# Keys interleaved by head: one 96-row transfer per key block, stacked queries through DRAM, and three rotated tiles with POOL's low part first

## The chip, the cores and the metric

One Trainium2 chip, all 8 cores. Every core runs the same program on its own 256 of the 2048 tokens (token c, c + 8, c + 16, ...), with no exchange between cores: each one computes the keys and values of the whole sequence. The metric is device time in microseconds (us) of the slowest core. Engines: TensorE (PE), VectorE (DVE), ScalarE (ACT), GpSimd (POOL), SyncE (SP), which here only issues DMAs.

## The reference, cut to what matters

```python
q, k, v = (split_heads(x @ ternary(w).T) for w in (w_q, w_k, w_v))  # x: 1 x 2048 x 512, 16 heads of 32
q, k = rope(q, cos, sin), rope(k, cos, sin)       # [x1*cos - x2*sin, x1*sin + x2*cos], halves of 16
probs = softmax(where(causal, -inf, q @ k.T * 32 ** -0.5))
x = layernorm(x + (probs @ v) @ ternary(w_o).T)
gate, up = silu(x @ w_gate * s_gate), x @ w_up * s_up       # int8 weights, 512 -> 2048
x = layernorm(x + (gate * up) @ w_down * s_down)
```

ternary(w): per 128 inputs, the mean magnitude times -1, 0 or 1. All in float32.

## The kernel before

Float32 operands are kept as a high part (float32r) and a low part (value less high part), and a product is three matmuls. Channels lie on the 128 partitions. G = 4 groups of 4 heads (HG = 4, HD = 32 features); tokens in NB = 4 blocks of 512.

**Projections** (`project_program`). The 12 tiles of w_v, w_k, w_q are made ternary in turn: ACT magnitude and sign (L500, L501), PE mean (L386), DVE scale and mask (L627, L629), POOL product (L310), ACT high part (L505), DVE low part (L635). PE's products stand in `PRODUCTS`: v blocks 0 and 1, k 0, q, k 1, v 2, k 2, k 3, v 3, four of each, twelve matmuls of 512 columns (L401) or, for q, 256. Three PSUM banks go round: a product waits until the one three before it has been read, by ACT's value copy (L524) or by the cosine below. ACT's copies of v block 1 stand in its weight loop, two at n = 8 and two at n = 9.

A k or q product is rotated in a **turn** u: DVE swaps halves within each 32 rows (L650, into one PSUM bank), multiplies by the cosine into `rotated[u % 2]` (L658) and by the sine into `turned[u % 2]` (L666); POOL adds (L326); ACT makes the high part (L536, L530); POOL the low part (L340). The cosine waits until turn u - 2's high and low parts are done. POOL's program for each product is: add of this turn, then low part of the turn before. In the four query turns DVE also makes the low part of x block 2 (L640) between cosine and sine; ACT makes its high part (L516) in two halves behind its high parts of turns k(0,3) and q(0,0).

**Row maxima** stand beside these products: for each of 16 key strips and 4 groups PE multiplies 128 keys by the queries of 4 heads in `q_diag`, a block-diagonal tile (L443, L448), and DVE takes the running maximum (L674 copy, L678 max). Two pairs of PSUM banks alternate, so unit m waits for DVE to have taken unit m - 2. The first four units run inside product v(2,0); units go on through v 2, k 2, k 3 (four each) and v(3,1) (sixteen). `q_diag` is zeroed by ACT (L543, four of 1024 columns) and filled (L553). At the end PE turns the maxima (L459), DVE reduces and negates them (L684), PE turns them back (L467) and ACT and DVE place them in rows 96 to 99 (L578, L726).

SP stores each key block's high and low parts in DRAM (L249, L251) and loads them back as **stacked keys** (`load_keys`, L105): rows 0 to 31 high, 32 to 63 low, 64 to 95 high, heads side by side along the row, three DMAs a slot. The **stacked queries** (high, high, low) are put together in `q_diag` by ACT, DVE and POOL after the last maximum (L584, L723, L377).

**Attention** (`attention_program`): per group 16 strips in the order 0, 1, 15, 2, 14, ...: PE scores over 100 rows (L854), ACT exponential (L951), DVE sum (L975), PE values (L875). The first scores wait for stacked queries, and each block's first use for its slot. SP refills six slots as they come free (L799 to L803), with the feed-forward's weights between. **Feed-forward** follows.

## Time and profile before

| | |
|---|---|
| median of 3 runs | 339.95 us (339.24 to 341.2) |
| the profiled execution | 342.2 us |
| its span, slowest core (5) | 340.2 us; the eight cores 332.1 to 340.2 |
| PE busy | 282.7 us, 83% |
| DVE, ACT, POOL busy | 219.1, 141.7, 119.1 us |
| DMA | 37.07 MB, 40.7% of 16 engines' time on SP's queue |
| L340, low parts of keys (POOL) | 16 of 1287 ns |
| L326, adds (POOL) | 20 of 1174 ns |
| L658, cosine of keys (DVE) | 16 of 689 ns, 14.1 us idle before them for L340 |
| store of a key tile, issue to landing | 2.4 us |
| load of a third of a key slot | 9.7 us (xt slots), 13.6 us (wk_lo) |

Start times are microseconds from the first instruction of core 5 unless another core is named. In a row of a timeline the first number is the start, the second the duration (of all, where x2 or more are merged), and the bracket behind it gives the engine's idle time before the row and what ended it. "issue" there is time for which the profile shows no releaser. Matmuls overlap, so their durations add up to more than the time that passes. "x16" is a count.

### The profile page before, as it was taken

The numbers are of one execution on the slowest core, as the hardware profiler recorded it, in microseconds if no ns is written. First come the engines' busy times: TensorE is split into PE (matmuls) and PEld (weight loads), VectorE is DVE, ScalarE is ACT, GpSimd is POOL, SyncE is SP. The second block draws the span as 40 slices with busy tenths as digits, with TensorE's granted clock in tenths as the row PEclk, the third lists the DMA queues.
The fourth block names the chain that finished last, engine by engine and source line by source line (L and its number), as shares of the span: only waits on it lengthen the run. The fifth ranks groups of instructions, "written<-read, shape, count | busy, mean of one in ns | idle before, by whom it ended". The sixth has DMA issues, their size and how long they took to land. (4 is left out here: it accounts for less than half of the span.)

```text
span 340.2 us, 5332 instructions; the slowest of 8 cores (332.1 to 340.2 us)
## 1 busy us (share of the span) xinstructions
PE 282.7 (83%) x1988; PEld 213.0 (63%) x1988; DVE 219.1 (64%) x336; ACT 141.7 (42%) x231; POOL 119.1 (35%) x112
## 2 busy tenths in 40 slices
PE   0899979749669999898988899985999758999980
PEld 0376658646347776566766566763677448999970
DVE  0696667446478899777566799895599533551115
ACT  2874751147411110143774346664266044533320
POOL 2287374654650038455500430220401011442223
PEclk9999979999969999999997879999699795999997
DMA  6936521344323002239796629999900000000001
GB/s 86 308 131 132 179 69 56 154 129 122 121 80 138 0 17 79 108 112 237 257 214 158 157 68 235 229 217 212 254 31 2 0 0 0 2 1 2 0 2 62
DMA packets 17273, 37.07 MB, mean 109 GB/s; under 512 B 2144, under 2 KB 2656, under 8 KB 17120
## 3 DMA queue, kind: packets, MB, share of 16 engines
q1 hardware_dynamic: 17248, 36.73, 40.7%
q8 instruction: 16, 0.26, 0.3%
q14 instruction: 9, 0.07, 0.1%
HBM read 27.81 MB, written 8.91 MB: 108 GB/s over the span
## 5 line engine op out<-in xcount | busy, mean ns | idle before, releaser
L951 ACT ACTIVATE at_probs<-ps 128x1024 f32<-128x1024 f32 (+7 forms) x64 | 38.3, 624 | 31.8 <-PE ps L859 31.2
L975 DVE TENSOR_TENSOR at_acc<-at_probs,at_acc 128x960 f32<-128x960 f32 (+14 forms) x60 | 48.6, 809 | 4.6 <-ACT at_probs L951 0.9
L326 POOL TENSOR_TENSOR pj_rotated<-pj_rotated,pj_turned 128x512 f32<-128x512 f32 (+1 forms) x20 | 23.5, 1174 | 58.7 <-DVE pj_turned L666 58.7
L678 DVE TENSOR_TENSOR pj_run_max<-ps,pj_run_max 128x960 f32<-128x960 f32 (+14 forms) x60 | 39.9, 686 | 6.3 <-PE ps L448 5.6
L443 PE MATMUL ps<-q_diag,pj_k_hi 128*128 128x256 f32 (+8 forms) x100 | 29.1, 358 | 10.3 <-DVE pj_run_max L674 5.1
L401 PE MATMUL ps<-wv_hi,xt_hi 128*128 128x512 f32 x64 | 30.7, 479 | 3.5 <-ACT v_all L524 2.0
L536 ACT ACTIVATE pj_k_hi<-pj_rotated 128x512 fp32r<-128x512 f32 x16 | 10.1, 631 | 50.6 <-POOL pj_rotated L326 50.6
L401 PE MATMUL ps<-xt_hi,wk_hi 128*128 128x512 f32 x64 | 28.5, 446 | 2.8 <-issue 2.6
L443 PEld LDWEIGHTS ps<-q_diag,pj_k_hi 128*128 128x128 f32 x100 | 18.9, 193 | 17.7 <-DVE pj_run_max L678 8.1
L1246 DVE SCALAR_TENSOR_TENSOR v_all<-ps,s_gu,v_all 128x256 f32<-128x256 f32 x16 | 7.7, 483 | 31.7 <-PE ps L1149 30.1
L1125 POOL TENSOR_TENSOR ff_fuse_lo<-v_all,ff_fuse_hi 128x256 fp32r<-128x256 f32 x16 | 15.0, 937 | 36.8 <-ACT ff_fuse_hi L1201 36.8
L819 POOL TENSOR_TENSOR at_w_abs<-at_w_abs,at_w_scale 128x512 f32<-128x512 f32 x4 | 5.7, 1416 | 61.8 <-DVE at_w_abs L983 61.8
L401 PE MATMUL ps<-wv_lo,xt_hi 128*128 128x512 f32 x64 | 26.0, 407 | 0.0
L401 PE MATMUL ps<-wv_hi,xt_lo 128*128 128x512 f32 x64 | 25.8, 403 | 0.0
L401 PE MATMUL ps<-xt_lo,wk_hi 128*128 128x512 f32 x64 | 25.1, 392 | 0.0
L401 PE MATMUL ps<-xt_hi,wk_lo 128*128 128x512 f32 x64 | 25.1, 392 | 0.0
L310 POOL TENSOR_TENSOR v_all<-v_all,pj_run_max 128x512 f32<-128x512 f32 x12 | 17.0, 1417 | 22.8 <-DVE v_all L629 22.7
L386 PE MATMUL ps<-v_all,mean_of 128*128 128x512 f32 x24 | 15.0, 737 | 9.6 <-ACT v_all L500 9.6
L875 PE MATMUL ps<-at_probs,v_all 128*32 128x256 f32 (+15 forms) x512 | 22.9, 299 | 0.0
L658 DVE TENSOR_TENSOR pj_rotated<-ps,pj_rope_t 128x512 f32<-128x512 f32 x16 | 11.0, 689 | 16.4 <-POOL pj_k_lo L340 14.1
L340 POOL TENSOR_TENSOR pj_k_lo<-pj_rotated,pj_k_hi 128x512 fp32r<-128x512 f32 x16 | 20.5, 1287 | 0.0
L524 ACT ACTIVATE v_all<-ps 128x512 f32<-128x512 f32 x16 | 9.2, 594 | 27.0 <-PE ps L401 26.9
(165 smaller groups left out, 685.6 us busy)
## 6 DMA issues: line engine op xcount, KB each, us to landing
parts<-pj_k_hi SPq DMA_DIRECT2D x16, 256.0 KB, 2.4
parts<-pj_k_lo SPq DMA_DIRECT2D x16, 256.0 KB, 2.2
xt_hi<-parts SPq DMA_DIRECT2D x15, 256.0 KB, 9.7
...
```

The source lines that it names most:

```text
L310: nc.gpsimd.tensor_tensor(w_abs[:, n % 4, :], w_abs[:, n % 4, :], w_sign[:, n % 4, :], ALU.mult).then_inc(quant_done, 1)
L326: nc.gpsimd.tensor_tensor(rotated[:, u % 2, 0:w], rotated[:, u % 2, 0:w], turned[:, u % 2, 0:w], ALU.add).then_inc(rope_done, 1)
L340: nc.gpsimd.tensor_tensor(to, rotated[:, u % 2, 0:w], hi.bitcast(F32), ALU.subtract).then_inc(split_lo, 1)
L386: nc.tensor.matmul(ps[:, 4 + n % 4, :], mean_of[:], w_abs[:, n % 4, :], start=True, stop=True).then_inc(mean_ready, 1)
L401: last = nc.tensor.matmul(to, lhs, rhs, start=(k == 0 and n == 0), stop=(k == KC - 1 and n == 2))
L443: nc.tensor.matmul(to, keys, q_diag[:, g, n * heads:(n + 1) * heads, TQ - made:], start=True, stop=False)
L658: nc.vector.tensor_tensor(rotated[:, u % 2, 0:w], ps[:, bank_of(r), 0:w], table[:, 0, :], ALU.mult).then_inc(cos_done, 1)
L678: nc.vector.tensor_tensor(there, here, there, ALU.max).then_inc(max_taken, 1)
L875: last = nc.tensor.matmul(ps_y[rows, g % 2, 0, seen(e)], v_all[:, j, g * P + h * HD:g * P + (h + 1) * HD], probs[:, e % PR, h, seen(e)], s ...
L951: nc.scalar.activation(to, here[:, :, :, seen(e)], ACT.Exp, scale=SCALE).then_inc(exp_done, 1)
L975: nc.vector.tensor_tensor(a, p, a, ALU.add).then_inc(added, 1)
L1125: nc.gpsimd.tensor_tensor(fuse_lo[:, o % 2, :], fuse[:, o % 2, :], fuse_hi[:, o % 2, :].bitcast(F32), ALU.subtract).then_inc(fuse_lo_done, 1)
```

## The change

- **Order of features.** The host orders the 128 channels of a group of w_q, w_k and of the rotation tables by feature and then head (row = 4 * feature + head), with the halves of a head 4 rows apart: the swap becomes `r ^ HG`.
- **Keys.** `parts` in DRAM becomes (group, block, 3, row, token); the high part is stored twice (SP: two DMAs instead of one for each tile). A slot is loaded by one DMA of 96 rows, in which four heads of 512 tokens are one run of 8 KB.
- **Queries.** A tile of its own, `q_stack`, takes the stacked queries: SP stores q_hi twice and q_lo once (512 KB each) and loads 96 rows back. ACT's, DVE's and POOL's copies of the tail are gone. `q_diag` belongs to the projections, is indexed head first, and is written by four multiplications on ACT of all 128 rows by a column of `head_rows` (0 or 1), which DVE makes at the start from the identity; it isn't zeroed any more.
- **Rotation.** `rotated` has three tiles, the cosine waits for turn u - 3; POOL does the low part of the turn before first, then the add.
- **Rest.** ACT copies v block 1 one tile each at n = 6 to 9; `neg_max` has two groups instead of four, so the third negation waits for the first turning back; `rope_own` lies in `run_max`'s memory; wherever a count of DMA increments was awaited it follows the new number.

```diff
 def load_keys(sp, s, parts, k_slots, k_loaded):
...
-    for r, part in enumerate((0, 1, 0)):
-        sp.dma_start(k_slots[slot_of(s)][r * HD:(r + 1) * HD].bitcast(F32),
-                     parts[part, g, b].rearrange("(j d) t -> d j t", d=HD)).then_inc(k_loaded[slot_of(s)], 16)
...
+    sp.dma_start(k_slots[slot_of(s)][0:MROW].bitcast(F32),
+                 parts[g, b].rearrange("r (d h) t -> (r d) h t", h=HG)).then_inc(k_loaded[slot_of(s)], 16)
...
-        neg_max = sb("neg_max", [P, G, QT, P], F32R)
+        neg_max = sb("neg_max", [P, 2, QT, P], F32R)
...
-        rope_own = sb("rope_own", [P, 2, TQ], F32)
         turned = sb("turned", [P, 2, BLK], F32)
-        rotated = sb("rotated", [P, 2, BLK], F32)
+        rotated = sb("rotated", [P, 3, BLK], F32)
+        q_diag, head_rows = sb("q_diag", [P, HG, G, TQ], F32R), sb("head_rows", [P, HG], F32)
         k_hi = sb("k_hi", [P, 2 * G, BLK], F32R)
         k_lo = sb("k_lo", [P, G, BLK], F32R)
...
-        w_sign = spare[:, 4:8, :]
-        wq = q_diag[:].rearrange("p (s a) h q -> p s (a h q)", s=2).rearrange("p s (k c) -> p s k c", c=C)
+        w_sign, rope_own = spare[:, 4:8, :], spare[:, 0, :].rearrange("p (a t) -> p a t", t=TQ)
+        wq = q_diag[:].rearrange("p (s a) g q -> p s (a g q)", s=2).rearrange("p s (k c) -> p s k c", c=C)
...
                         sp.wait_ge(split_hi, u + 1)
-                        sp.dma_start(parts[0, g, b], k_hi[:, (b % 2) * G + g, :].bitcast(F32)).then_inc(hi_stored[g], 16)
+                        for r in (0, 2):
+                            sp.dma_start(parts[g, b, r], k_hi[:, (b % 2) * G + g, :].bitcast(F32)).then_inc(hi_stored[g], 16)
                         sp.wait_ge(split_lo, u + 1)
-                        sp.dma_start(parts[1, g, b], k_lo[:, g, :].bitcast(F32)).then_inc(lo_stored[g], 16)
+                        sp.dma_start(parts[g, b, 1], k_lo[:, g, :].bitcast(F32)).then_inc(lo_stored[g], 16)
...
                 store_keys(0)
                 load_rope(2)
+                sp.wait_ge(split_hi, TURN["q", 0, G - 1] + 1)
+                for r in range(2):
+                    sp.dma_start(q_parts[r], q_hi[:].bitcast(F32)).then_inc(q_hi_stored, 16)
                 for half in range(2):
                     load_x(4, half)
+                sp.wait_ge(split_lo, TURN["q", 0, G - 1] + 1)
+                sp.dma_start(q_parts[2], q_lo[:].bitcast(F32)).then_inc(q_lo_stored, 16)
                 store_keys(1)
+                sp.wait_ge(q_hi_stored, 32)
+                sp.wait_ge(q_lo_stored, 16)
+                sp.dma_start(q_stack[0:MROW].bitcast(F32),
+                             q_parts.rearrange("r (d h) g q -> (r d) h g q", h=HG)).then_inc(q_loaded, 16)
                 load_rope(3)
                 store_keys(2)
...
-                sp.wait_ge(hi_stored[0], 16 * 3)
+                sp.wait_ge(hi_stored[0], 32 * 3)
...
                 for g in range(G):
-                    sp.wait_ge(hi_stored[g], 16 * NB)
+                    sp.wait_ge(hi_stored[g], 32 * NB)
                     sp.wait_ge(lo_stored[g], 16 * NB)
...
-                    nc.gpsimd.tensor_tensor(rotated[:, u % 2, 0:w], rotated[:, u % 2, 0:w], turned[:, u % 2, 0:w],
+                    nc.gpsimd.tensor_tensor(rotated[:, u % 3, 0:w], rotated[:, u % 3, 0:w], turned[:, u % 2, 0:w],
                                             ALU.add).then_inc(rope_done, 1)
...
-                    nc.gpsimd.tensor_tensor(to, rotated[:, u % 2, 0:w], hi.bitcast(F32), ALU.subtract).then_inc(split_lo, 1)
+                    nc.gpsimd.tensor_tensor(to, rotated[:, u % 3, 0:w], hi.bitcast(F32), ALU.subtract).then_inc(split_lo, 1)
...
                 pending = None
                 for product in PRODUCTS:
                     u = TURN.get(product)
+                    if pending is not None:
+                        low(pending)
                     if u is not None:
                         add_parts(u)
-                    if pending is not None:
-                        low(pending)
                     pending = u
                     if product in (("k", 2, 0), ("k", 2, 1)):
                         low_tokens(4, range(2 * product[2], 2 * product[2] + 2))
-                pool.wait_ge(max_ready, NM)
-                pool.wait_ge(split_lo, len(ROTATED))
-                for n, (r, h) in enumerate(STACK_BY_POOL):
-                    at_least(pool, stacked_by_pool, n)
-                    nc.gpsimd.tensor_copy(*stacked(r, h)).then_inc(stacked_by_pool, 1)
...
-                        nc.tensor.matmul(to, keys, q_diag[:, g, n * heads:(n + 1) * heads, TQ - made:],
+                        nc.tensor.matmul(to, keys, q_diag[:, n * heads:(n + 1) * heads, g, TQ - made:],
...
-                        last = nc.tensor.transpose(ps[:, slot(NM + g), t * P:(t + 1) * P], neg_max[:, g, t, :].bitcast(F32),
+                        last = nc.tensor.transpose(ps[:, slot(NM + g), t * P:(t + 1) * P], neg_max[:, g % 2, t, :].bitcast(F32),
...
                     if kind == "q":
-                        nc.scalar.activation(q_hi[:, g, :], rotated[:, u % 2, 0:TQ], ACT.Copy).then_inc(split_hi, 1)
+                        nc.scalar.activation(q_hi[:, g, :], rotated[:, u % 3, 0:TQ], ACT.Copy).then_inc(split_hi, 1)
                         return
...
-                        act.wait_ge(hi_stored[g], 16 * (b - 1))
+                        act.wait_ge(hi_stored[g], 32 * (b - 1))
                         act.wait_ge(max_ready, UNIT[(b - 1) * TB - 1, g] + 1)
-                    nc.scalar.activation(k_hi[:, (b % 2) * G + g, :], rotated[:, u % 2, :], ACT.Copy).then_inc(split_hi, 1)
-                def clear_diagonal(gs):
+                    nc.scalar.activation(k_hi[:, (b % 2) * G + g, :], rotated[:, u % 3, :], ACT.Copy).then_inc(split_hi, 1)
+                def place_queries(heads):
                     act.wait_ge(prod_ready, NUMBER["q", 0, G - 1] + 1)
-                    act.wait_ge(rows_zeroed, 1)
-                    for g in gs:
-                        nc.scalar.activation(q_diag[:, g].rearrange("p h q -> p (h q)"),
-                                             neg_max[:].bitcast(F32).rearrange("p g t h -> p (g t h)"),
-                                             ACT.Copy).then_inc(diag_zeroed, 1)
-                def place_queries(heads):
-                    act.wait_ge(diag_zeroed, G)
                     act.wait_ge(split_hi, TURN["q", 0, G - 1] + 1)
+                    act.wait_ge(head_rows_set, 1)
                     for h in heads:
-                        rows = slice(h * HD, (h + 1) * HD)
-                        nc.scalar.activation(q_diag[rows, :, h, :], q_hi[rows].bitcast(F32), ACT.Copy).then_inc(diag_done, 1)
+                        nc.scalar.activation(q_diag[:, h], q_hi[:].bitcast(F32), ACT.Copy,
+                                             scale=head_rows[:, h:h + 1]).then_inc(diag_done, 1)
...
-                    if n in (8, 9):
-                        for t in range(2 * (n - 8), 2 * (n - 8) + 2):
-                            copy_values(1, t)
+                    if 6 <= n <= 9:
+                        copy_values(1, n - 6)
...
-                    nc.scalar.activation(q_diag[MROW:P, g, :, :],
+                    nc.scalar.activation(q_stack[MROW:P, :, g, :],
...
-                    if product in (("q", 0, 3), ("k", 1, 0)):
-                        clear_diagonal(range(0, 2) if kind == "q" else range(2, 4))
                     if product in (("k", 1, 1), ("k", 1, 2)):
                         place_queries(range(2 * i - 2, 2 * i))
...
-                    if product == ("v", 3, 1):
-                        act.wait_ge(max_ready, NM)
-                        act.wait_ge(split_lo, TURN["q", 0, G - 1] + 1)
-                        stack_queries(STACK_BY_ACT[:2])
                     if product == ("v", 3, 2):
                         place_maxima(0)
                         place_maxima(1)
-                        stack_queries(STACK_BY_ACT[2:])
...
-                    at_least(dve, split_hi, u - 1)
-                    at_least(dve, split_lo, u - 1)
-                    nc.vector.tensor_tensor(rotated[:, u % 2, 0:w], ps[:, bank_of(r), 0:w], table[:, 0, :],
+                    at_least(dve, split_hi, u - 2)
+                    at_least(dve, split_lo, u - 2)
+                    nc.vector.tensor_tensor(rotated[:, u % 3, 0:w], ps[:, bank_of(r), 0:w], table[:, 0, :],
...
                     dve.wait_ge(max_turned, g + 1)
-                    nc.vector.tensor_reduce(neg_max[:, g, :, MROW:MROW + HG].rearrange("p t h -> p h t"),
+                    at_least(dve, max_back, g - 1)
+                    nc.vector.tensor_reduce(neg_max[:, g % 2, :, MROW:MROW + HG].rearrange("p t h -> p h t"),
...
+                dve.wait_ge(consts, 2)
+                nc.vector.tensor_reduce(head_rows[:], ident[:].rearrange("p (d h) -> p h d", h=HG), AX_X,
+                                        ALU.add).then_inc(head_rows_set, 1)
...
-                dve.wait_ge(max_ready, NM)
-                dve.wait_ge(split_lo, TURN["q", 0, G - 1] + 1)
                 for g in range(G):
                     negate_maxima(g)
-                    if g:
-                        nc.vector.tensor_copy(*stacked(*STACK_BY_DVE[g - 1])).then_inc(stacked_by_dve, 1)
...
-                nc.vector.tensor_copy(q_diag[MROW:P, G - 1, :, :],
+                nc.vector.tensor_copy(q_stack[MROW:P, :, G - 1, :],
...
-                        for sem_of, mine in zip(stacks, (STACK_BY_ACT, STACK_BY_DVE, STACK_BY_POOL)):
-                            pe.wait_ge(sem_of, len(mine))
+                        pe.wait_ge(q_loaded, 16)
                     if i in FIRST_USE:
-                        pe.wait_ge(k_loaded[slot_of(s)], 48 * (s // NS + 1))
+                        pe.wait_ge(k_loaded[slot_of(s)], 16 * (s // NS + 1))
...
-                                         q_stack[0:NROW, g, h, :], start=(h % 2 == 0), stop=False)
+                                         q_stack[0:NROW, h, g, :], start=(h % 2 == 0), stop=False)
...
-        parts = nc.dram_tensor("parts", (2, G, NB, P, BLK), F32, kind="Internal").ap()
+        parts = nc.dram_tensor("parts", (G, NB, 3, P, BLK), F32, kind="Internal").ap()
+        q_parts = nc.dram_tensor("q_parts", (3, P, G, TQ), F32, kind="Internal").ap()
...
+    row = np.arange(P)
+    feature = (row % HG) * HD + (row // HG % 2) * (HD // 2) + row // (2 * HG)
+    rope = rope[feature]
+    for n in "kq":
+        w[n] = w[n].reshape(G, P, C)[:, feature].reshape(C, C)
```

## Rows read from the trace of the kernel before

**Rows 1.** the cores' list: span from first to last instruction, mean granted clock
```profile
core 6: 336.0 us, clock 0.927
```

**Rows 2.** waits of core 5: who waited for whom, us in total, times, longest
```profile
DVE pj_rotated L658 <- POOL pj_k_lo L340: 18.3, 12, 2.2
```

**Rows 3.** timeline of PE: start, duration, what it ran, in brackets idle before
```profile
51.46 0.39 PE L401 MATMUL ps<-xt_hi,wk_lo 128*128 128x512 f32 x1
...
54.18 0.39 PE L401 MATMUL ps<-xt_hi,wk_lo 128*128 128x512 f32 x1
...
74.17 0.47 PE L401 MATMUL ps<-xt_hi,wk_hi 128*128 128x512 f32 x1 [2.27 <-issue]
...
96.43 1.17 PE L443 MATMUL ps<-q_diag,pj_k_hi 128*128 128x480 f32 x2 [5.09 <-DVE pj_run_max L674]
...
100.78 0.57 PE L443 MATMUL ps<-q_diag,pj_k_hi 128*128 128x448 f32 x2
...
133.42 0.53 PE L443 MATMUL ps<-q_diag,pj_k_hi 128*128 128x288 f32 x2 [0.80 <-DVE pj_run_max L678]
...
154.35 0.41 PE L443 MATMUL ps<-q_diag,pj_k_hi 128*128 128x320 f32 x1 [0.84 <-DVE pj_run_max L678]
```

**Rows 4.** stretch 88.4 to 100: length, busy of each engine, granted clock, DMA
```profile
88.40:100.00 11.60, 6.46 (x26) 4.08 (x26) 6.74 (x10) 2.08 (x4) 6.21 (x6) 0.71 0.23 90
```

**Rows 5.** timelines of ACT, DVE and POOL up to the first rotation
```profile
44.37 1.07 ACT L524 ACTIVATE v_all<-ps 128x512 f32<-128x512 f32 x2
...
50.50 0.69 DVE L627 SCALAR_TENSOR_TENSOR pj_run_max<-ps,pj_run_max 128x512 f32<-128x512 f32 x1 [2.21 <-PE ps L386]
...
56.87 1.29 POOL L326 TENSOR_TENSOR pj_rotated<-pj_rotated,pj_turned 128x512 f32<-128x512 f32 x1 [3.34 <-DVE pj_turned L666]
```

**Rows 6.** timelines of POOL and ACT in the rotations
```profile
60.15 1.29 POOL L340 TENSOR_TENSOR pj_k_lo<-pj_rotated,pj_k_hi 128x512 fp32r<-128x512 f32 x1
...
64.25 1.27 POOL L340 TENSOR_TENSOR pj_k_lo<-pj_rotated,pj_k_hi 128x512 fp32r<-128x512 f32 x1
...
75.84 0.74 POOL L340 TENSOR_TENSOR q_lo<-pj_rotated,q_hi 128x256 fp32r<-128x256 f32 x1
...
84.28 1.29 POOL L326 TENSOR_TENSOR pj_rotated<-pj_rotated,pj_turned 128x512 f32<-128x512 f32 x1 [1.56 <-DVE pj_turned L666]
...
68.39 0.63 ACT L536 ACTIVATE pj_k_hi<-pj_rotated 128x512 fp32r<-128x512 f32 x1 [3.44 <-POOL pj_rotated L326]
```

**Rows 7.** timelines of DVE and ACT: subtractions beside POOL and alone; placing queries
```profile
38.14 1.37 DVE L635 TENSOR_TENSOR wk_lo<-v_all,wk_hi 128x512 fp32r<-128x512 f32 x1 [0.60 <-ACT wk_hi L505]
...
70.06 0.68 DVE L640 TENSOR_TENSOR xt_lo<-x_raw,xt_hi 128x512 fp32r<-128x512 f32 x1
...
82.57 2.15 ACT L553 ACTIVATE q_diag<-q_hi 32x1024 fp32r<-32x1024 f32 x2
```

**Rows 8.** timeline of DVE: the first maxima
```profile
95.16 2.34 DVE L674 COPY pj_run_max<-ps 128x1024 f32<-128x1024 f32 x2
```

**Rows 9.** timelines of DVE and PE ahead of the attention
```profile
176.41 1.23 DVE L684 TENSOR_REDUCE pj_neg_max<-ps 128x8 fp32r<-128x1024 f32 x1
...
178.39 1.23 DVE L726 CAST q_diag<-ps 32x1024 fp32r<-32x1024 f32 x1
...
180.19 0.71 PE L854 MATMUL ps<-q_diag,xt_hi 100*128 100x256 f32 x4 [2.06 <-PEq L216]
```

**Rows 10.** scores: core 6's first and last (ns min/median/max), core 5's longest idle
```profile
L854 PE MATMUL ps<-q_diag,xt_hi x80: 276/283/583, 179.0 to 248.4; 100*128 100x256 f32 x80
...
237.25 1.22 PE L854 MATMUL ps<-q_diag,xt_lo 100*128 100x256 f32 x4 [3.11 <-DMA xt_lo<-parts]
```

**Rows 11.** DMA: issue of block 3's load, its landing; rate, 148 to 152
```profile
169.43 1.26 SPq L109 DMA_DIRECT2D wk_hi<-parts  x3
...
DMA to landing us min/median/max: 3.2/3.9/4.6
...
GB/s 0 0 0 0 0 205 328 389 369 369 430 369 123 41 0 0 0 0 0 0 0 0 0 0 164 164 246 164 82 0 82 492 82 0 164 82 0 82 82 82
```

36 lines of the change are left out of this document (14 added, 22 removed).

## The prediction

> **What bounds the kernel now.** I read the cores' spans first, then the waits, then the timeline of each engine up to the first scores of the attention, then the DMA. The profiled execution took 342.2 us: a span of 340.2 on core 5 and 2.0 around it; the median of the runs is 339.95, 2.25 under it. Core 5 is the odd one, since core 6 has 336.0 [rows 1]. The kernel is three stages in a row: projections with row maxima, attention from 180.19 on [rows 9], feed-forward. The change touches the first and the key loads of the second, so I ask what TensorE (PE) waits for there. The chain that ended last only reaches back into the feed-forward and says nothing on it.
>
> The largest wait that fits the change: VectorE's (DVE) cosine product waited 18.3 us in 12 times for POOL's subtraction L340 [rows 2]. With two `rotated` tiles the cosine of turn u waits for low(u-2), and POOL does that after add(u-1): one turn after another runs through DVE and POOL with nothing beside it. A key turn takes 4.10 us, from one low part to the next [rows 6], more than the 2.72 us that PE needs for its twelve matmuls (51.46 to 54.18, [rows 3]). PE pays in three places. It reaches k block 1 at 74.17 [rows 3]. The fifth maxima unit starts at 100.78, because DVE reached the first two copies at 95.16 [rows 8], behind the last cosine of block 1: PE idle 5.09 us [rows 3], with a mean granted clock of 0.71 in that stretch [rows 4]. And five times in k blocks 2 and 3 PE waits for a maximum that DVE takes late: 0.80, 0.78, 0.87, 0.78, 0.84, together 4.1 us (first and last in [rows 3]). A smaller stall lies ahead of these: PE waits for the bank of a value copy that ScalarE (ACT) makes at 44.37 only, late in its queue, and DVE then waits 2.21 us for PE at 50.50 [rows 5].
>
> **The change part by part.** I follow core 5's clock.
>
> Value copies one step each from n=6. The first moves from behind n=8's work (44.37, [rows 5]) to the end of n=6, near 38.7. PE then starts its fourth v product at 42.4 and ends near 45.2 instead of 49.4. The mean of the last weight tile comes as much earlier; DVE waited 2.21 us for it at 50.50 [rows 5]. What is late next is POOL's product of the weight tile before, so the gain on the first rotation is that 2.2 us: the first add at 54.6 instead of 56.87 [rows 5].
>
> POOL's low part first, three tiles. The turn is now add(u), high(u) on ACT, low(u), add(u+1): 1.29 + 0.03 + 0.63 + 0.05 + 1.25 = 3.25 us by [rows 6], the small terms the handovers, with DVE out of the ring (it needs low(u-3)). The price is that ACT's high part lies inside POOL's ring. k block 0: adds at 54.6, 57.85, 61.1, 64.35, last low part done at 67.6. Then the queries. DVE's low tokens of x (L640) stand between cosine and sine, and wait for ACT, which does those tokens only after the last high part (66.3 + 0.6), when POOL is in its low part. What happens then is in [rows 7]: such an operation takes 0.68 us alone, but 1.37 when a POOL operation is running, so it starts when POOL ends, at 67.6. Sine, then the first query add at 68.75. By the same rows POOL's low part waits for L640 in the next turns: a query turn is 0.72 + 0.4 + 0.25 + 0.74 = 2.1 us (0.74 from [rows 6], 0.25 the rest of L640). Four of them: the first add of k block 1 at 77.0 +/- 1 instead of 84.28 [rows 6], 7.3 earlier. The Trainium skill, "SBUF — State Buffer", section "SBUF: two separate sides", has the rule: a DVE operation with two SBUF inputs and a GpSimd operation that reads SBUF exclude one another for the whole instruction. It speaks against packing POOL more densely, and by that rule the trace agrees; without it the four query turns would be some 1.5 us shorter.
>
> PE behind it. The bank of k1's first product comes free with the second query's cosine, at 69.5 instead of 74.17, but PE has ended its last query product at 63.7: 5.8 us idle in one piece, where there were three of 2.2. After the 5.09 us of [rows 3] PE ran on at half its clock, 1.2 for 2.4 GHz: two matmuls of 480 columns took 1.17 at 96.43, two of 448 took 0.57 at 100.78. That lasted some 4 us, of which half is lost; I charge the same here, 1.9 us (bounds 0 and 3). So k block 1 ends at 82.5, cosine of its last turn at 83.8, first copy of a maximum at 83.95 instead of 95.16, two copies, sine, third maximum: fifth unit at 88.05 instead of 100.78 [rows 3]. **Gain to here 12.7 us** (14.6 if the clock stays up, 11.6 at the other bound). ACT must have placed the diagonal by 83.2: it no longer clears it, and the four placements (1.06 each, two in 2.15 by [rows 7]; now of 128 rows, but of the same 1024 columns) end at 81.1.
>
> k blocks 2 and 3: the cosine needs a low part three turns back, so the five idles go, **4.1 us**. Next late is PE itself: from 133.42 to 154.35 four products took 5.23 each, 4.4 without their idle 0.8, against 4.1 on DVE and 3.25 in POOL's ring. Bounds 2.5 and 4.1.
>
> Tail: DVE loses three query copies of about 0.7. Its last negation starts when PE's turning ends, 175.75 instead of 176.41; with the handover that was there, the last copy ends 0.9 before its 179.6 and the scores start **0.9 us** sooner [rows 9]. POOL's and ACT's copies go too; they were beside this. Bounds 0.6 and 1.1.
>
> At nothing: the reduction for `head_rows` (DVE is idle until the first mean is there), the smaller `neg_max`, the strided query operands, the host's row order. The queries' way through DRAM is three stores of 512 KB and one load; SP waits for them with store_keys(1) before and rope(3), store_keys(2) behind it in its queue, needed 30 us later, and q_stack is first read 80 us later. If that cover were gone it would cost one landing, 4.6 us [rows 11].
>
> Keys stored three times instead of twice: 4 MB more, 1 MB of it in block 3, where the last keys must land before the load of block 3 is issued (169.43), which lands 4.6 after its last piece's issue, near 175, and is needed by the third scores at 181.4. The 1 MB costs 2.6 us at the 400 GB/s of [rows 11] and 7 at the 144 GB/s by which those three pieces landed; the stretch is 5 us shorter (4.1 + 0.9); against it, low(k2, 3) now follows its high part at once, 4.3 us earlier, and so do wo and the first two key loads. 6.4 of slack + 4.3 - 5 = 5.7: on the path 0, up to 1.3.
>
> One transfer of 96 rows with 8 KB runs instead of three of 32 rows with 2 KB runs. wo, loaded in 8 KB runs on 128 rows, moved at 328 to 430 GB/s [rows 11]; I expect the key load between the two. This pays only where PE waits for keys: core 5 waited 3.11 us at 237.25 [rows 10] and 1.10 once before, 4.2 together; core 6 not at all. So 4.2 on core 5, 0 on core 6.
>
> **Sum.** 12.7 + 4.1 + 0.9 = 17.7. Core 6: first scores from 179.0 [rows 10] to 161.3, and 157.0 us behind them unchanged: span 318.3. Core 5: 340.2 - 17.7 - 4.2 = 318.3. With 2.0 around it 320.3; less the 2.25 by which the median lies under this execution: **318 us**.
>
> **The rivals.** (a) Merging the key loads brings nothing, the slowest core goes on waiting for keys: 340.2 - 17.7 = 322.5, median 322. For: the bytes are the same, and the attention now begins with the same queue. Against: 8 KB runs moved faster. (b) The wait moves to ACT: low parts wait for high parts, and high(k1,0) stands behind two placements that themselves wait for the last query (76.2 + 2.1 = 78.3, needed at 78.3); placements with a per-row scale or L640 collisions that cost 1 us in each of four query and two key turns add 6 and an idle PE another 1.9 at the low clock: 326. (c) Slower than before: the 96-row transfer is slower than three of 32, since all its pieces finish with the slowest. 9.4 MB of keys come in the attention; to eat 17.7 us and come out over 340 their rate must fall to about two thirds of what it is. Priced at half: 20 us more than that, about 350. (d) Better: the clock does not fall at 69, and core 5's slow matmuls after 237.25 go: 315.
>
> **How the numbers follow.** Forecast 318 with its own spread (315.5 to 320.5): 0.47. (a) 0.15, (b) 0.18, (d) 0.12, (c) 0.04, and 0.04 for a gain eaten otherwise, near 340. The range takes in (a), (b) and (d): 312 to 328. A measurement here tells 0.5% (1.7 us) from no change. Faster 0.93, same 0.03, slower 0.04.
>
> **What would show it.** POOL's adds of block 0 3.25 apart; first add of k block 1 near 77; DVE's first maximum copy near 84; no PE wait for `run_max` between 116 and 140; no DVE wait for L340 in keys; PE slow for some 4 us after an idle near 65; first scores near 162; keys landing in less time. I am wrong if DVE is seen waiting for POOL in the query turns by more than 1 us each, if PE waits for `k_hi` or the diagonal, or if the third scores wait for a DMA.

## The result, and the profile after

The changed kernel takes **320.3 us** (median of 4 runs, 319.44 to 321.99) against 339.63 (339.24 to 341.2) for the kernel before beside it: ratio 0.943, 95% interval 0.9375 to 0.9482, so 5.7% or 19.3 us faster. I had forecast 318 with a range of 312 to 328. The profiled execution took 321.99, a span of 319.9 on core 3.

The page of the changed kernel: the span, the busy time of the engines, PE's granted clock in 40 slices of 8.0 us, and the row of the stores of the keys' high parts (count, KB each, us to landing).

```profile
span 319.9 us, 5303 instructions; the slowest of 8 cores (315.5 to 319.9 us)
...
PE 279.5 (87%) x1988; PEld 212.9 (67%) x1988; DVE 216.7 (68%) x334; ACT 134.3 (42%) x223; POOL 115.5 (36%) x109
...
PEclk9999999987999999999975977999999878999996
...
parts<-pj_k_hi SPq DMA_DIRECT2D x32, 256.0 KB, 5.4
```

PE's work is nearly the same (282.7 us before), it only waits less: 87% of the span instead of 83%. Core 5, the slowest before at 340.2, is now one of the quick ones with 316.4, and core 3 is last.

Where the time went is best seen at four marks on each core: first add of the rotations (L330), first maximum copy (L651), first scores (L828), end. Line numbers are those of the changed kernel: add L330, low part L344, cosine L635, low tokens L617. Timelines of core 3, POOL and DVE and PE mixed in the order of time:

```profile
54.99 1.29 POOL L330 TENSOR_TENSOR pj_rotated<-pj_rotated,pj_turned 128x512 f32<-128x512 f32 x1 [3.34 <-DVE pj_turned L643]
...
58.27 1.30 POOL L330 TENSOR_TENSOR pj_rotated<-pj_rotated,pj_turned 128x512 f32<-128x512 f32 x1
...
60.31 1.29 POOL L344 TENSOR_TENSOR pj_k_lo<-pj_rotated,pj_k_hi 128x512 fp32r<-128x512 f32 x1 [0.74 <-ACT pj_k_hi L534]
...
67.28 1.34 DVE L617 TENSOR_TENSOR xt_lo<-x_raw,xt_hi 128x512 fp32r<-128x512 f32 x1 [5.12 <-ACT xt_hi L514]
...
69.95 0.77 PE L399 MATMUL ps<-xt_hi,wk_hi 128*128 128x512 f32 x1 [6.03 <-issue]
...
77.48 1.28 POOL L330 TENSOR_TENSOR pj_rotated<-pj_rotated,pj_turned 128x512 f32<-128x512 f32 x1 [0.53 <-DVE pj_turned L643]
...
85.12 2.54 DVE L651 COPY pj_run_max<-ps 128x1024 f32<-128x1024 f32 x2
...
163.33 0.71 PE L828 MATMUL ps<-q_stack,xt_hi 100*128 100x256 f32 x4 [1.73 <-PEq L210]
```

The adds are 3.28 apart (4.10 before, [rows 6]), with ACT's high part as the 0.74 of idle time in POOL's ring. The stretches of PE's clock on core 3 (length, busy us of PE, weight loads, DVE, ACT, POOL, granted clock, DMA share, GB/s):

```profile
64.00:70.00 6.00, 0.05 (x1) 0.08 (x1) 2.60 (x6) 1.81 (x4) 4.05 (x4) 0.92 0.72 264
70.00:76.00 6.00, 6.00 (x15) 4.70 (x16) 4.92 (x14) 2.43 (x6) 4.28 (x6) 0.51 0.36 90
```

And the waits of core 3 from 50 to 165 (who for whom: us in total, times, longest), the answer to [rows 2]:

```profile
PE ps L441 <- DVE pj_run_max L655: 0.6, 2, 0.3
...
DVE pj_rotated L635 <- POOL pj_k_lo L344: 0.3, 1, 0.3
```

DVE's 18.3 us of waiting for POOL's low part are down to 0.3, and PE's idles for a maximum to two of 0.3. In numbers, forecast against the slowest core, us:

| | forecast | after, core 3 | after, all cores (median) | before, all cores (median) |
|---|---|---|---|---|
| first add | 54.6 | 54.99 | 51.8 to 55.0 (53.2) | 51.6 to 56.9 (55.2) |
| first add to first maximum copy | 29.35 | 30.1 | 29.1 to 30.1 (29.6) | 38.2 to 38.3 (38.3) |
| from there to first scores | 78.55 | 78.2 | 78.2 (78.2) | 84.9 to 86.2 (85.3) |
| first scores to the end | 155.8 | 156.6 | 155.6 to 157.0 (155.9) | 154.7 to 160.0 (156.5) |
| span | 318.3 | 319.9 | | |

The forecast column follows core 5 of the prediction: 54.6, copy at 83.95, scores at 180.19 - 17.7 = 162.5, end at 318.3. The first add and the last stretch differ by up to 5 us from core to core. The two stretches between them differ far less (in the changed kernel by 1.1 and 0.05 us), and so tell smaller differences than the times do. I use them below. In some runs the cores of one die show a lower clock and the time is some per cent longer; the medians below take in every run, the ratios leave those runs out.

### The profile page after: what moved, and what is told of

The parts are those of the page before. It is cut to its first block and busy times, and to the rows that moved or that the text cites. A ratio compares the mean times of both kernels' runs of the same rounds, so it can differ in the third digit from the quotient of the medians.

```text
span 319.9 us, 5303 instructions; the slowest of 8 cores (315.5 to 319.9 us)
## 1 busy us (share of the span) xinstructions
PE 279.5 (87%) x1988; PEld 212.9 (67%) x1988; DVE 216.7 (68%) x334; ACT 134.3 (42%) x223; POOL 115.5 (36%) x109
## 5 line engine op out<-in xcount | busy, mean ns | idle before, releaser
L399 PE MATMUL ps<-xt_hi,wk_hi 128*128 128x512 f32 x64 | 29.6, 462 | 6.3 <-issue 6.3
L330 POOL TENSOR_TENSOR pj_rotated<-pj_rotated,pj_turned 128x512 f32<-128x512 f32 (+1 forms) x20 | 23.5, 1175 | 30.1 <-DVE pj_turned L643 30.1
L399 PE MATMUL ps<-wv_hi,xt_hi 128*128 128x512 f32 x64 | 30.0, 468 | 0.7 <-DVE wv_lo L612 0.7
L1220 DVE SCALAR_TENSOR_TENSOR v_all<-ps,s_gu,v_all 128x256 f32<-128x256 f32 x16 | 7.7, 484 | 31.7 <-PE ps L1123 30.1
L441 PE MATMUL ps<-pj_q_diag,pj_k_hi 128*128 128x256 f32 (+8 forms) x100 | 27.6, 343 | 0.9 <-DVE pj_run_max L655 0.6
L399 PE MATMUL ps<-xt_hi,wk_lo 128*128 128x512 f32 x64 | 26.1, 408 | 0.0
L399 PE MATMUL ps<-xt_lo,wk_hi 128*128 128x512 f32 x64 | 26.1, 408 | 0.0
L399 PE MATMUL ps<-wv_lo,xt_hi 128*128 128x512 f32 x64 | 25.2, 393 | 0.0
L399 PE MATMUL ps<-wv_hi,xt_lo 128*128 128x512 f32 x64 | 25.0, 391 | 0.0
L344 POOL TENSOR_TENSOR pj_k_lo<-pj_rotated,pj_k_hi 128x512 fp32r<-128x512 f32 x16 | 20.6, 1288 | 10.4 <-ACT pj_k_hi L534 10.4
L849 PE MATMUL ps<-at_probs,v_all 128*32 128x256 f32 (+15 forms) x512 | 24.1, 309 | 0.0
L441 PEld LDWEIGHTS ps<-pj_q_diag,pj_k_hi 128*128 128x128 f32 x100 | 18.6, 188 | 6.2 <-DVE pj_run_max L655 2.6
L828 PE MATMUL ps<-q_stack,xt_hi 100*128 100x256 f32 x80 | 16.0, 329 | 4.5 <-ACT at_probs L925 2.7
```

The source lines that it names most:

```text
L330: nc.gpsimd.tensor_tensor(rotated[:, u % 3, 0:w], rotated[:, u % 3, 0:w], turned[:, u % 2, 0:w], ALU.add).then_inc(rope_done, 1)
L344: nc.gpsimd.tensor_tensor(to, rotated[:, u % 3, 0:w], hi.bitcast(F32), ALU.subtract).then_inc(split_lo, 1)
L399: last = nc.tensor.matmul(to, lhs, rhs, start=(k == 0 and n == 0), stop=(k == KC - 1 and n == 2))
L441: nc.tensor.matmul(to, keys, q_diag[:, n * heads:(n + 1) * heads, g, TQ - made:], start=True, stop=False)
L828: nc.tensor.matmul(banks[:, h // 2, h % 2, :], k_slots[slot_of(s)][0:NROW, h, (j % TB) * P:(j % TB + 1) * P], q_stack[0:NROW, h, g, :], st ...
L849: last = nc.tensor.matmul(ps_y[rows, g % 2, 0, seen(e)], v_all[:, j, g * P + h * HD:g * P + (h + 1) * HD], probs[:, e % PR, h, seen(e)], s ...
```

## The experiments

Each kernel ran beside the kernel before, which took 340.3 to 341.1 in those series and 339.6 beside the changed kernel, so ratios are compared, not times. "Stretch A" is first add to first copy, "stretch B" from there to the first scores, in the profiled execution, as the median of its cores. Filler matmuls are extra work with a result nobody reads; nothing else leaves out or adds work except as its diff shows.

| kernel | median us | ratio, 95% | A, median | B, median |
|---|---|---|---|---|
| changed | 320.3 | 0.943, 0.9375 to 0.9482 | 29.6 | 78.2 |
| old ring | 336.6 | 0.988, 0.9841 to 0.9912 | 38.3 | 84.9 |
| ring alone on before | 325.9 | 0.955, 0.9495 to 0.9603 | 29.3 | 78.8 |
| two tiles, low first | 320.0 | 0.939, 0.9353 to 0.9425 | 29.4 | 77.9 |
| three tiles, add first | 315.9 | 0.930, 0.9273 to 0.9326 | 24.9 | 78.0 |
| filler | 318.2 | 0.936, 0.9334 to 0.9391 | 27.5 | 78.2 |
| tokens in k1 | 319.0 | 0.939, 0.9361 to 0.9423 | 28.9 | 78.8 |
| tokens in k1, add first | 315.3 | 0.926, 0.9222 to 0.9291 | 24.3 | 77.9 |
| add first, filler | 315.5 | 0.926, 0.9197 to 0.9321 | 24.4 | 77.9 |
| three key loads | 321.6 | 0.943, 0.9394 to 0.9464 | 29.6 | 78.6 |
| one store of the high part | 321.1 | 0.940, 0.9355 to 0.9453 | 29.1 | 78.2 |
| add first, filler, one store | 317.1 | 0.926, 0.9195 to 0.9331 | 24.4 | 77.9 |
| values late | 322.0 | 0.945, 0.9395 to 0.9496 | 29.8 | 78.2 |

**Old ring: is it the ring?** Theory: DVE and POOL going round one turn after another cost 14.6 us; rival: the transfers brought the gain.

```diff
-        rotated = sb("rotated", [P, 3, BLK], F32)
+        rotated = sb("rotated", [P, 2, BLK], F32)
...
-                    if pending is not None:
-                        low(pending)
                     if u is not None:
                         add_parts(u)
+                    if pending is not None:
+                        low(pending)
...
-                    at_least(dve, split_lo, u - 2)
+                    at_least(dve, split_lo, u - 1)
```

> The changed kernel with both halves of the rotation's change undone: two rotated tiles (the cosine waits for turn u - 2) and POOL's add ahead of the low part of the turn before; the new layout, the one key transfer, the queries through DRAM and the early value copies stay. My theory (the gain is the ring DVE and POOL): of 17.7 us, 12.7 - 2.2 + 4.1 = 14.6 come back, so about 335 us; key turns 4.1 apart in block 0, five idles of PE of 0.8 in key blocks 2 and 3, first maximum copy near 93. Rival (the merged key transfer or the queries' way through DRAM bring the gain): 320 to 323 us, key turns again 4.1 apart, but with no effect on the end.

It took 336.6; the two ratios differ by 0.045, 15.2 us of 339.6. Stretch A is 38.3 again, as before the change. Its waits on core 3, from 50 to 175, are those of [rows 2]:

```profile
DVE pj_rotated L635 <- POOL pj_k_lo L344: 18.2, 12, 2.2
...
PE ps L441 <- DVE pj_run_max L651: 5.1, 1, 5.1
PE ps L441 <- DVE pj_run_max L655: 4.6, 7, 0.9
```

The rival is out: with the new transfers and the old ring only some 4 us of 19 are left. By the marks, the ring is worth 8.7 us in stretch A and 6.7 in stretch B.

**Ring alone on the kernel before**, the same question from the other side.

```diff
-        rope_own = sb("rope_own", [P, 2, TQ], F32)
-        rotated = sb("rotated", [P, 2, BLK], F32)
+        rotated = sb("rotated", [P, 3, BLK], F32)
...
+                    if pending is not None:
+                        low(pending)
                     if u is not None:
                         add_parts(u)
-                    if pending is not None:
-                        low(pending)
...
```

> The kernel before with the rotation's change alone: three rotated tiles, POOL's low part first (rope_own moved into run_max's memory to make room). Theory: first add stays at 56.9, turns 3.3 apart, first maximum copy 10.5 us sooner than 95.2, five idles of PE gone: 14.6 us off, and core 5 goes on waiting for keys, so 325 us; first scores of core 5 near 165.6. Rival (the layout and transfers bring most): 333 to 338.

325.9, and 0.045 off by ratio, 15.3 us: the ring brings the same 15 with or without the rest. Stretch B is 0.6 longer than in the changed kernel (78.8 against 78.2). I put that down to the tail with its copies by the engines, priced at 0.9 (bounds 0.6 and 1.1); the old ring against the kernel before gives 0.35 for the same thing (84.92 against 85.27). The first add is late, at 56.2 on the latest of the eight cores, and three cores waited 0.6 to 1.1 us once for keys.

**Two tiles: the order or the third tile?** The prediction said that the five idles go because the cosine needs a low part three turns back.

```diff
-        rotated = sb("rotated", [P, 3, BLK], F32)
+        rotated = sb("rotated", [P, 2, BLK], F32)
...
-                    at_least(dve, split_lo, u - 2)
+                    at_least(dve, split_lo, u - 1)
```

> The changed kernel with two rotated tiles instead of three, POOL's low part still first. Theory A (the order alone opens the ring: low(u-2) now stands ahead of add(u-1) in POOL's program, so the cosine of u starts while POOL adds u-1 and it has 3.3 us for 1.3 us of work): key turns stay 3.3 apart, the time within 1 us of the changed kernel, 319.5 to 321.5. Theory B, as the prediction words it (the five idles go because the cosine needs a low part three turns back): the idles of key blocks 2 and 3 return at least in part, 323 to 325, with DVE waiting for the low part.

320.0: with the low part first, the third tile brings nothing that the times can tell. Rows of core 3, DVE's cosine, POOL's adds:

```profile
57.23 0.69 DVE L635 TENSOR_TENSOR pj_rotated<-ps,pj_rope_t 128x512 f32<-128x512 f32 x1 [0.74 <-POOL pj_k_lo L344]
...
60.51 0.69 DVE L635 TENSOR_TENSOR pj_rotated<-ps,pj_rope_t 128x512 f32<-128x512 f32 x1 [1.15 <-POOL pj_k_lo L344]
```
```profile
57.06 1.30 POOL L330 TENSOR_TENSOR pj_rotated<-pj_rotated,pj_turned 128x512 f32<-128x512 f32 x1
...
60.33 1.26 POOL L330 TENSOR_TENSOR pj_rotated<-pj_rotated,pj_turned 128x512 f32<-128x512 f32 x1
```

DVE waits for the low part again, but while POOL adds the turn before: the cosine at 60.51 lies inside the add at 60.33, and the adds stay 3.27 apart. PE's waits for a maximum stay at 0.5 us in two on this core. So a wait of DVE is no sign of a ring by itself; in the kernel before it counted because POOL had already spent its add.

At one place the wait does count, at the end of k block 1. Core 2 had PE's full clock there, and its last cosine, first copy and third maxima unit stand so:

```profile
80.71 0.69 DVE L635 TENSOR_TENSOR pj_rotated<-ps,pj_rope_t 128x512 f32<-128x512 f32 x1 [1.18 <-POOL pj_k_lo L344]
81.31 2.35 DVE L651 COPY pj_run_max<-ps 128x1024 f32<-128x1024 f32 x2
```
```profile
82.58 0.70 PE L441 MATMUL ps<-pj_q_diag,pj_k_hi 128*128 128x480 f32 x2 [1.22 <-DVE pj_run_max L651]
```

Stretch A is 29.3 to 29.4 on all eight cores, whether PE ran at its lower clock there (six cores) or not (two). With three tiles and the full clock it is 27.5 (the filler below). So the third tile is worth up to 1.9 us once PE keeps its clock, and in the changed kernel the slow PE hides it.

**Three tiles with the add first: the other single half.**

```diff
-                    if pending is not None:
-                        low(pending)
                     if u is not None:
                         add_parts(u)
+                    if pending is not None:
+                        low(pending)
```

> The changed kernel (three rotated tiles) with POOL's add ahead of the low part of the turn before. Theory from the runs so far (what mattered is that the cosine no longer waits for the low part that POOL does behind an add; either the order or the third tile does that): with both the tile and the add first, POOL's ring no longer holds ACT's high part, its turn is 1.28 + 1.26 = 2.54 us and PE's 2.72 sets the pace, so block 0's adds 2.7 apart instead of 3.27, first maximum copy some 2.5 us sooner, 317.5 to 318.5 us. Rival (low part first is worth something by itself, as it frees tiles sooner): adds no closer, DVE waiting for L344 again, 321 to 325.

315.9, 0.013 under the changed kernel by ratio (intervals apart), 4.4 us: **faster than both kernels**, by more than I expected. POOL on core 3:

```profile
55.79 1.29 POOL L330 TENSOR_TENSOR pj_rotated<-pj_rotated,pj_turned 128x512 f32<-128x512 f32 x1 [0.73 <-DVE pj_turned L643]
57.04 1.29 POOL L344 TENSOR_TENSOR pj_k_lo<-pj_rotated,pj_k_hi 128x512 fp32r<-128x512 f32 x1
58.29 1.29 POOL L330 TENSOR_TENSOR pj_rotated<-pj_rotated,pj_turned 128x512 f32<-128x512 f32 x1
59.53 1.29 POOL L344 TENSOR_TENSOR pj_k_lo<-pj_rotated,pj_k_hi 128x512 fp32r<-128x512 f32 x1
60.78 1.28 POOL L330 TENSOR_TENSOR pj_rotated<-pj_rotated,pj_turned 128x512 f32<-128x512 f32 x1
```

Back to back: 2.49 a turn instead of 3.28, since ACT's high part lies beside a low part of the turn before. It was even under the 2.72 of a product, as PE's first products lay ready before DVE came to them. The last high part then comes earlier, so ACT's tokens too (DVE waits 1.90 for them instead of 5.12), and PE is idle 2.17 before k block 1 instead of 6.03. Either half of the change opens the old ring; the change made both, and its low-first half gives away the 4.4 us that the third tile allows.

**Filler: what does the idle PE cost besides the time?**

```diff
                     multiply(product)
+                    if product == ("q", 0, G - 1):
+                        for n in range(24):
+                            nc.tensor.matmul(ps[:, 4 + n % 4, :], wk_hi[:, n % 4, 0:P], xt_hi[:, 1, n % 4, :],
+                                             start=True, stop=True)
```

> The changed kernel with 24 matmuls of 512 columns, whose result nobody reads, in PE's queue between the last query product and the first of k block 1, where PE was idle for 6 us and then ran 13 matmuls at a granted clock of 0.51. Theory (that idle costs the clock, not only itself): k block 1's matmuls follow each other every 0.228 us instead of 0.427, its last product is ready about 2.6 to 3 us sooner, the first maximum copy near 82 where it was 85, 317.3 to 318.5 us. Rival (the POOL ring sets the end of block 1 anyway, the slow clock is beside it): 319.5 to 321.5.

318.2, as the theory has it, though by the ratio alone its interval still touches the changed kernel's. Stretch A tells it apart: 27.4 to 27.5 on all eight cores, where it was 29.1 to 30.1. Core 3, PE behind the filler (matmuls 0.23 apart from then on, 0.43 without it), and DVE's first copy (line numbers behind the filler are 4 higher):

```profile
62.06 5.62 PE L490 MATMUL ps<-xt_hi,wk_hi 128*128 128x512 f32 x24
68.35 0.47 PE L399 MATMUL ps<-xt_hi,wk_hi 128*128 128x512 f32 x1 [0.68 <-issue]
```
```profile
80.75 2.54 DVE L655 COPY pj_run_max<-ps 128x1024 f32<-128x1024 f32 x2
```

So the lower level of PE's clock (1.2 of 2.4 GHz, granted 0.51 in 70 to 76 above) costs 1.6 to 2.7 us, median 2.1, on the path; I had charged 1.9. The slowest core happened to pay the whole 2.7.

**Low tokens in k block 1's turns**: is DVE's wait for ACT the cause of the idle PE?

```diff
-                        if kind == "q":
+                        if PRODUCTS[r - 1][0:2] == ("k", 1):
                             low_tokens(3, g)
```

> The changed kernel with DVE's low part of x block 2 (four operations of 512 columns) moved from the four query turns to the four turns of k block 1. Theory: the 6 us in which PE idles come from DVE, which waits 5.1 us for ACT's high part of these tokens between cosine and sine of the first query, so that the second query's cosine and with it PE's bank come late. Moved, k block 1 starts near 65.5 instead of 70, the low clock goes, the queries' turns set the pace (first add of k1 near 76), first maximum copy near 81 instead of 85: 315.5 to 317 us. Rival (the operations cost as much in k1's turns and v block 2 waits for them): 319 to 321.

319.0. The cause is right and the gain is not: on core 3 PE idles only 1.48 and 0.30 ahead of k block 1, but just 0.6 of stretch A goes. PE, ACT and DVE of core 3 show the new wait, the last fence the stretch around it:

```profile
77.52 1.22 PE L441 MATMUL ps<-pj_q_diag,pj_k_hi 128*128 128x512 f32 x2 [2.62 <-ACT pj_q_diag L542]
```
```profile
75.30 2.17 ACT L542 ACTIVATE pj_q_diag<-q_hi,pj_head_rows 128x1024 fp32r<-128x1024 f32 x2
```
```profile
69.78 0.68 DVE L617 TENSOR_TENSOR xt_lo<-x_raw,xt_hi 128x512 fp32r<-128x512 f32 x1
...
79.23 1.77 DVE L617 TENSOR_TENSOR xt_lo<-x_raw,xt_hi 128x512 fp32r<-128x512 f32 x1
```
```profile
76.00:84.00 8.00, 6.48 (x20) 4.30 (x21) 7.88 (x10) 2.73 (x4) 6.52 (x5) 0.57 0.23 46
```

PE arrives before ACT has placed the diagonal (rival b of the prediction), is at the lower clock behind that (0.57) instead of before, and L617 takes up to 1.77 beside POOL where it takes 0.68 alone.

**Both of these** (this edit and the add first):

```diff
-                        if kind == "q":
+                        if PRODUCTS[r - 1][0:2] == ("k", 1):
                             low_tokens(3, g)
...
-                    if pending is not None:
-                        low(pending)
                     if u is not None:
                         add_parts(u)
+                    if pending is not None:
+                        low(pending)
```

> Both of these: low part of x block 2 in k block 1's turns, and POOL's add first with three tiles. Theory: the two add, since one shortens k0's turns by 0.55 us each and the other takes the stall behind them: adds of block 0 2.7 apart, first add of k1 near 73, first maximum copy near 78: 312.5 to 315 us. Rival (beyond the first of them the pace is set by PE or by ACT's placements): no better than the better one alone, 315.5 to 318.

315.3: within the uncertainty of the add first alone. Stretch A is 24.3 to 24.4 on all cores, against 24.3 to 25.6. The rival holds: beyond the first of them something else sets the pace.

**Add first with a short filler**: is the clock the difference between 24.3 and 25.6?

```diff
                     multiply(product)
+                    if product == ("q", 0, G - 1):
+                        for n in range(9):
+                            nc.tensor.matmul(ps[:, 4 + n % 4, :], wk_hi[:, n % 4, 0:P], xt_hi[:, 1, n % 4, :],
+                                             start=True, stop=True)
```

> Three rotated tiles with POOL's add first, and nine filler matmuls of 512 columns behind the last query product. With the add first PE is idle for 2.2 us there; behind it five of eight cores ran k block 1's first matmuls at a granted clock near 0.76 and took their first maximum copy 25.4 us after the first add, where the three others took it after 24.3. Theory (the slower cores lose 1.1 us to the clock): all eight at 24.3, 315 us, against 315.9 without filler. Rival (chance of the cores, no clock effect at so short an idle): 24.3 and 25.4 mixed as before, 315.5 to 316.5.

The expectation speaks of five slow cores of eight; in the trace of the add first there are four (25.4 to 25.6), and four are not (24.3 to 24.4). With the filler all eight took 24.35 to 24.40, and none is slow. The two kinds, cores 1 and 3 of the add first without filler:

```profile
65.00:72.00 7.00, 6.71 (x23) 5.45 (x24) 6.26 (x17) 2.69 (x6) 7.00 (x8) 0.76 0.51 186
```
```profile
65.00:72.00 7.00, 6.70 (x30) 5.60 (x31) 6.25 (x17) 2.68 (x6) 7.00 (x8) 1.00 0.54 186
```

After the same idle of 2.2 us one core did 23 matmuls in 7 us and the other 30. In time it is 315.5 against 315.9, too near to tell.

**Three key loads: what is the merge worth?**

```diff
-    sp.dma_start(k_slots[slot_of(s)][0:MROW].bitcast(F32),
-                 parts[g, b].rearrange("r (d h) t -> (r d) h t", h=HG)).then_inc(k_loaded[slot_of(s)], 16)
+    for r in range(3):
+        sp.dma_start(k_slots[slot_of(s)][r * HD:(r + 1) * HD].bitcast(F32),
+                     parts[g, b, r].rearrange("(d h) t -> d h t", h=HG)).then_inc(k_loaded[slot_of(s)], 16)
...
```

> The changed kernel with each key slot loaded by three DMAs of 32 rows, from the new layout in DRAM, so the runs stay 8 KB long. The prediction says that the merge pays only where PE waits for keys. Theory: no core waits for keys in the changed kernel, and three transfers of 8 KB runs land as one does, so 319.5 to 321.5. Rival (one transfer instead of three is what removed core 5's waits): one or two cores wait for keys in the attention again, 1 to 4 us, and the slowest core is at 321.5 to 325.

321.6 by median, but the same ratio as the changed kernel: no difference that the times can tell. The trace shows what the rival said it would: two cores waited for keys, 2.44 and 2.19 us; this is core 7:

```profile
219.74 0.74 PE L829 MATMUL ps<-q_stack,xt_lo 100*128 100x256 f32 x4 [2.19 <-DMA xt_lo<-parts]
```

and its stretches from 45 to 75 us behind the first scores, against core 3 of the changed kernel (last two numbers: DMA share and GB/s):

```profile
208.00:223.00 15.00, 12.81 (x156) 8.88 (x155) 10.74 (x17) 8.73 (x16) 0.00 (x0) 0.92 1.03 202
223.00:238.00 15.00, 14.47 (x200) 10.75 (x200) 13.75 (x18) 7.80 (x14) 4.21 (x3) 0.96 0.53 123
```
```profile
208.00:223.00 15.00, 14.11 (x188) 10.31 (x186) 13.70 (x21) 10.38 (x19) 1.19 (x3) 1.00 1.02 236
223.00:238.00 15.00, 14.12 (x204) 10.77 (x203) 14.17 (x19) 9.01 (x17) 4.32 (x4) 1.00 0.19 45
```

With the engines' share full in both, three loads move 202 GB/s and one moves 236, so the queue is through sooner. But core 7 is the slowest of its kernel. A plain pair is core 0 of the changed kernel and core 0 of this one, from 30 to 45 us behind the first scores:

```profile
191.76:206.76 15.00, 14.38 (x188) 10.12 (x180) 12.13 (x16) 7.75 (x15) 4.08 (x3) 0.96 1.02 275
```
```profile
191.82:206.82 15.00, 14.39 (x192) 10.06 (x184) 12.12 (x16) 7.74 (x15) 4.07 (x3) 0.96 1.03 260
```

In that stretch, with the share full on every core, the eight cores move 242 to 293 GB/s with one load (median 281.5) and 205 to 265 with three (257), which is 9% less. The runs in DRAM are 8 KB in both, so this much is the merging and not the run length. With three loads and 2 KB runs the medians are 236 (before) and 248 (ring alone), so the longer runs may have a share of their own. Over all 14 profiled kernels: with one DMA per slot 1 core of 72 waited for keys (1.01 us); with two or three, 12 of 40 (0.5 to 3.1 us). Core 7 took 159.4 us behind its first scores, the other core that waited 155.6, the rest 155.6 to 157.1: such a wait costs 0 to 4 us and only where it hits the last core.

**One store of the high part**: what do the 4 MB cost?

```diff
-                        for r in (0, 2):
-                            sp.dma_start(parts[g, b, r], k_hi[:, (b % 2) * G + g, :].bitcast(F32)).then_inc(hi_stored[g], 16)
+                        sp.dma_start(parts[g, b, 0], k_hi[:, (b % 2) * G + g, :].bitcast(F32)).then_inc(hi_stored[g], 16)
...
-    sp.dma_start(k_slots[slot_of(s)][0:MROW].bitcast(F32),
-                 parts[g, b].rearrange("r (d h) t -> (r d) h t", h=HG)).then_inc(k_loaded[slot_of(s)], 16)
+    sp.dma_start(k_slots[slot_of(s)][0:2 * HD].bitcast(F32),
+                 parts[g, b, 0:2].rearrange("r (d h) t -> (r d) h t", h=HG)).then_inc(k_loaded[slot_of(s)], 16)
+    sp.dma_start(k_slots[slot_of(s)][2 * HD:MROW].bitcast(F32),
+                 parts[g, b, 0].rearrange("(d h) t -> d h t", h=HG)).then_inc(k_loaded[slot_of(s)], 16)
...
```

> The changed kernel with each high part stored once, as before; a slot is loaded by two DMAs, one of 64 rows (high, low) and one of 32 (high again). That takes away 4 MB of stores on each core. The prediction puts the third store at 0, up to 1.3 us. Theory: 319.5 to 321 us, the first scores at the same place after the first add (107.7 to 108.3 us). Rival (stores of all eight cores compete with the loads of keys): 1 to 2.5 us less time behind the first scores, which is now 155.6 to 157 us.

Ratio 0.940 against 0.943, B 78.2 in both: nothing that the times can tell. The stores themselves do land later with the third: 5.4 us behind their issue in the changed kernel, and here

```profile
parts<-pj_k_hi SPq DMA_DIRECT2D x16, 256.0 KB, 2.6
```

but nothing on the path waits for them. Three cores waited 0.5 to 0.7 for keys again; here the slots were loaded by two DMAs. The same edit on the kernel with the add first and nine fillers:

> The same with each high part stored once and a slot loaded by two DMAs. Theory: if the third store costs something in the changed kernel it does here as well, so this stands to the one without as the two stand in the changed kernel: 0 to 1.3 us less, 314 to 315 us. Rival (stores matter more in a kernel whose stages are shorter, because the last keys must land before the third scores): 312.5 to 313.5.

Equal ratios, 0.926. The edit takes away stores and splits the load at once, so a small cost of the one could hide a small gain of the other; the equal stretch B speaks against it. Within that, the third store is free, and it buys the single transfer.

**Values late**: the copies of v block 1 back to n = 8 and 9.

```diff
-                    if 6 <= n <= 9:
-                        copy_values(1, n - 6)
+                    if n in (8, 9):
+                        for t in range(2 * (n - 8), 2 * (n - 8) + 2):
+                            copy_values(1, t)
```

> The changed kernel with ScalarE's copies of v block 1 back at n = 8 and 9, two at a time. The prediction charges 2.2 us for them: the first add comes 2.2 later, and all behind it. Where the first add lies differs by up to 5 us from core to core with the arrival of the weights, so I look at the median core: now 53.3, then 55 to 55.5, and the time 322.5. Rival (the slowest core is the one whose weights come late, and there the copies are not what is waited for): the median core's first add later, the slowest core's the same, time 320 to 321.

The median core's first add is at 55.9, the latest core's at 56.4 (53.2 and 55.0 in the changed kernel). Over all profiled kernels the latest of the eight first adds lies at 56.2 to 56.9 with the late copies (three kernels, mean 56.5) and at 53.3 to 55.0 with the early ones (eleven, mean 54.1): 2.4 us, against 2.2 charged. The time, 322.0 and a ratio of 0.945 against 0.943, says between 0.6 and 1.7, with intervals that overlap; a part may be lost, but the times can't tell it from 2.2, nor from nothing.

## Why the prediction came out as it did

**What bounds it, and the ring.** Right: 12.7 - 2.2 + 4.1 = 14.6 us were charged to it, and undoing or adding it alone moved 15.2 and 15.3. Split at the first copy, 8.9 were charged to stretch A and 5.6 to stretch B; undoing it moved 8.7 and 6.7, so B was priced 1 us low. The forecasts of the turn (3.25, measured 3.28), the first add of k1 (77.0, 77.48), and the PE idle (5.8, 6.03) came out.

**The query turn.** Forecast 2.1, measured 1.95, but not by the terms given. The 0.25 for DVE's low tokens holding up POOL is not there: POOL's low part starts 0.53 us behind its add and behind ACT's high part, and with the low tokens moved out of these turns (tokens in k1) the turns are 1.95 to 2.03. So the 1.5 us that four query turns were said to lose to this were not lost. Only the first such operation was held up for long, as forecast (1.34 us at 67.28; the later ones took 0.68 to 0.81).

**The reason given for blocks 2 and 3 was wrong.** "The cosine needs a low part three turns back, so the five idles go": with two tiles they go as well. The order was enough there, because low(u-2) then stands ahead of add(u-1). And I took the price that I named, "ACT's high part lies inside POOL's ring", as given with the third tile, when it belongs to the order alone. I never worked out the halves by themselves; the add-first half would have come to 1.29 + 1.25 = 2.54 from the same [rows 6].

**The clock**: 1.9 charged, 1.6 to 2.7 measured by the filler (median 2.1), within the bounds 0 and 3. The stretch at the lower clock was 5.6 us on core 3 and not 4; core 3 alone is 0.7 over by that.

**Value copies** 2.2, seen 2.4 at the latest first add. **Tail** 0.9, measured 0.6 and 0.35, at and under the lower bound. **Third store** 0, and nothing measured.

**The merge** is the term that was mis-sized. The forecast removed core 5's waits for keys and they are gone, on all eight cores (156.0 and less behind the first scores on six, 157.0 at most). But the step took them for a trait of core 5, worth 4.2 us. The runs show that another core waits each time, and that three loads in place of one cost nothing by ratio and 1.3 us by median. The forecast fall was 22.0 us (339.95 to 318) and the measured one 19.3; 320.3 lies nearer to rival (a), 322, than to 318. That it lies in the range proves nothing for this step: the range took in the rival as well, and core 6, which never waited for keys, gave the same 318.3 by luck.

The ground given for faster loads, "wo moved at 328 to 430 GB/s", misreads [rows 11] too. This is what SP issued there in the kernel before, and the count of packets from 148 to 152:

```profile
147.74 0.32 SPq L251 DMA_DIRECT2D parts<-pj_k_lo  x1
148.10 0.43 SPq L285 DMA_DIRECT2D x_raw<-w_t  x1
```
```profile
DMA packets 168, 0.46 MB, mean 115 GB/s; under 512 B 16, under 2 KB 16, under 8 KB 144
```

The nine slices with those rates add up to 262 KB in 0.9 us, which is the 256 KB store of a low part in 128 packets of 2 KB. The load of wo, in 8 KB runs, came behind it and landed 8.5 us after its issue. The direction still came out, by the rates above.

**The 2.3 us between 318 and 320.3**: the span was forecast at 318.3 and was 319.9: 0.4 by the first add, 0.8 in stretch A (0.7 of it the clock), -0.3 in stretch B, 0.8 behind the scores. The step that failed there is the choice of the core: I followed cores 5 and 6 of one execution, but which core is last is drawn anew by the arrival of the weights (first adds from 49.2 to 56.9 in these traces) and by the clock, and the slowest of eight draws high in both. Of the rest 0.1 lies around the span and 0.6 is the last step, 2.25 us from this execution to the median, which was 1.69 here.

**Shown, and only argued.** Shown by runs with one thing changed: the ring, the order, the clock behind the queries, the stall by the tokens. Within what the times can tell: that the third store costs nothing. Only read from traces: that merged loads are quicker, that the difference in stretch B is the tail, that the third tile counts once PE keeps its clock. Not tried: filler matmuls ahead of the attention (below), and the low part first with two tiles and fillers.
